# Ten of 39 slot tiles turned by DMA instead of TensorE, with a new order of the work before the first expert product

## The chip, the cores and the metric

The kernel runs on the 8 cores of one Trainium2 chip. Each core works on one batch entry of 2048 tokens by itself. The metric is the device time in microseconds (us) of the slowest core.

## The reference

```
x   = layernorm(x + rwkv_attention(x))            # x: 8 x 2048 x 1024
x   = layernorm(x + moe(x))

moe(x): logits = x @ W_router.T + b_router        # 8 experts
        w      = softmax(logits), kept only for the top 2 experts of a token
        out    = sum over e of w[e] * (x @ W_experts[e].T + b_experts[e])
```

The attention has k, v and r products, a decaying scan over the tokens of k*v, a sigmoid gate by r, and an output product. Only the two chosen experts of a token matter, so the kernel computes only these.

## The kernel before

**Attention.** Forty units (`UNITS`, one chunk of tokens times 128 of the channels each) make v, k and r by TensorE (L377), with ScalarE and VectorE behind it. The last unit is number NF+15. In between, and after them, 16 token tiles of 128 rows go through the output product `omm(i)` (L398), the residual and statistics `norm(i)` on VectorE (L694), `apply(i)` on ScalarE (L1055, which writes the normalised tile X1), a transposition `otr(i)` (L411), its copy out of PSUM `x1t(i)` on ScalarE (L1068) and the router product `ort(i)` (L426). The tiles 8 to 12 (`SQ`) get their variance from a ScalarE pass over the squares. SyncE loads the residual rows and stores each X1 tile to HBM (`keep`).

**Routing.** VectorE finds the top two experts (`top2`), TensorE sums ranks (`rank`, L435), VectorE makes places (`slots`), one-hot planes (`onehots`) and, after a TensorE product (`inverse`, L451), the index tables (`tables`). The work is done twice: group 0 for tokens 0 to 1023, group 1 for the rest. Group 0 feeds slot tiles 0 to 8, group 1 the slot tiles 9 to 38.

**Expert stage.** There are 39 slot tiles of 128 gathered rows each, all of one expert. For slot tile j:

- `gather(j)` (GpSimd, L286): an indirect DMA reads 128 rows of x1_d into one of NG = 4 buffers `xg`. It waits until the buffer has been turned.
- `turn(j)` (TensorE, L463): eight 128x128 transpositions from `xg` into PSUM (`psX`), issued behind `fmm(j-2)`.
- `xcopy(j)` (ScalarE, L1074): PSUM to one of NX = 2 buffers `xsT`, behind `ysb(j-2)`.
- `fmm(j)` (TensorE, L490): 16 products of 512 columns with the expert's weights. The expert's column is read from SBUF into a register just ahead (L476).
- `ysb(j)` (ScalarE, L1080) casts to one of three buffers `yb`, and `scatter(j)` (GpSimd, L293) writes the rows to `y_d` by an indirect DMA.

Every engine works its own list in the order written. GpSimd's list is gathers 0 to 5, then scatter(j) followed by gather(j+6). Ahead of them it has issued the expert weights (L266), the last of them after the last unit. SyncE has nothing to do between `keep` and `load(0)`. Bias products (`bias`, L524) stand behind fmm(9) to fmm(16) and fmm(18) to fmm(22), and gate transpositions (`gtr`, L513) behind fmm(8) and fmm(17). Group 1's `rank` stands inside fmm(3) and its `inverse` inside fmm(6).

**End.** `load(i)` (SyncE, L1211) reads two y rows per token, `combine(i)` (VectorE, L928 and L930) adds them for tiles 0 to 12, `final` (ScalarE) normalises and SyncE stores. Load(0) waits for scatters 0 to 22 and load(8) for scatters 0 to 32. Tiles 13 to 15 are summed on TensorE (`finish`, L550) after GpSimd has waited for all scatters and loaded their rows (L356).

Of the kernel before, what the change touches and what calls it, by code (L numbers as in the profile page):

```python
# [15 lines left out]
DC = 8  # L16
NE = 8
# [12 lines left out]
NF = len(FIRST)  # L30
# [5 lines left out]
ATILES = 23  # L36
CTILES = 33
HI = ((0, ATILES), (EARLY, NT - EARLY))
NG = 4
NX = 2  # L40
WARM = 30
SQ = range(8, 13)
TOB = (2, 0, 1)
# [10 lines left out]
def build_nc():  # L54
# [17 lines left out]
    with ExitStack() as outer:  # L72
# [3 lines left out]
        def sem(name):  # L76
            return outer.enter_context(nc.semaphore(name))
# [111 lines left out]
        d_gb = [sem(f"d_gb{i}") for i in range(3)]  # L189
        d_gt = [sem(f"d_gt{i}") for i in range(TC, TT)]  # L190
        d_out = [sem(f"d_out{i}") for i in range(ND)]
        d_outT = sem("d_outT")

        iota_done, consts_done = sem("iota_done"), sem("consts_done")
        lam_done, decay_done = sem("lam_done"), sem("decay_done")
# [59 lines left out]
        def _(g):  # L255
# [20 lines left out]
            def gather(j):  # L276
                if j == 0:
                    g.wait_ge(inv_done, 1)
                    g.wait_ge(attn_done, NU)
                    g.wait_ge(d_x1A, 16 * TA)  # L280
                if j == EARLY:
                    g.wait_ge(inv_done, 2)
                    g.wait_ge(d_x1B, 16 * TB)
                if j >= NG:
                    g.wait_ge(pe_tr, j - NG + 1)
                g.indirect_dma_start(  # L286
                    out=xg[j % NG][:], out_offset=None, in_=x1_d[0:(TA if j < EARLY else TT) * 128, :],
                    in_offset=bass.IndirectOffsetOnAxis(ap=gi[:, j:j + 1], axis=0),
                    bounds_check=tokens, oob_is_err=False).then_inc(d_xg[j % NG], 16)

# [68 lines left out]
        def _(t):  # L359
# [21 lines left out]
            def omm(i):  # L381

                c = [k for k, (t0, nt) in enumerate(CHUNKS) if t0 <= i < t0 + nt][0]
                ps = psY if i < TC else pr[(1, 2, 0)[i - TC]]
                if i == 0:
                    t.wait_ge(d_wo, 16)
                elif i < TC:
                    t.wait_ge(y_done, i)
                elif i < TC + 2:
                    t.wait_ge(v_ev, NU)  # L390
                    t.wait_ge(kv_done, NU)
                    t.wait_ge(r_ev, NU)
                else:
                    t.wait_ge(y_done, TC)
                for dc in range(DC):
                    t.wait_ge(attn_done, UNITS.index((c, dc)) + 1)
                    for h in range(2):
                        ins = t.matmul(ps[:, h * 512:(h + 1) * 512],  # L398
                                       X1[:, i * 1024 + dc * 128:i * 1024 + (dc + 1) * 128],
                                       wob[:, dc * 1024 + h * 512:dc * 1024 + (h + 1) * 512],  # L400
                                       start=(dc == 0), stop=(dc == DC - 1))
                ins.then_inc(pe_y, 1)
# [51 lines left out]

            def turn(j):

                t.wait_ge(d_xg[j % NG], 16 * (j // NG + 1))
                if j < 2:
                    t.wait_ge(y_done, TT - 1)
                else:  # L460
                    t.wait_ge(xsT_ev, j - 1)
                for dc in range(DC):
                    ins = t.transpose(psX[j % 2][:, dc * 128:(dc + 1) * 128],  # L463
                                      xg[j % NG][:, dc * 128:(dc + 1) * 128], ident[:])
                ins.then_inc(pe_tr, 1)

            def fmm(j):

                if j == 0:
                    for e in range(NE):  # L470
                        t.wait_ge(d_we[e], 16 * DC)
                    t.wait_ge(te_done, 1)
                if j == EARLY:
                    t.wait_ge(te_done, 2)
                k = 0 if j < EARLY else 1
                t.load(te_reg, te[j:j + 1, k:k + 1])  # L476
                col = t.snap(te_reg, min_val=0, max_val=7 * 1024)
                t.wait_ge(xsT_ev, j + 1)
                if j < 2:
                    t.wait_ge(y_done, (TT - 2, TT)[j])  # L480
                else:
                    t.wait_ge(yb_ev, j - 1)
                ps = pr[(j + 1) % 2]
                for dc in range(DC):
                    if dc == 4 and j == 3:
                        rank(1)
                    if dc == 4 and j == 6:
                        inverse(1)
                    for h in range(2):
                        ins = t.matmul(ps[:, h * 512:(h + 1) * 512], xsT[j % NX][:, dc * 128:(dc + 1) * 128],  # L490
                                       W[dc][:, bass.ds(col + 512 if h else col, 512)],
                                       start=(dc == 0), stop=(dc == DC - 1))
                ins.then_inc(pe_fm, 1)

                for v in (col, col + 512):
                    for dc in range(DC):
                        t.free_register(t.to_reg(v * 2 + (W0 + dc * 16384)))
                    t.free_register(t.to_reg(v * 2))
                t.free_register(t.to_reg(col + 512))
                t.free_register(t.to_reg(col))  # L500
# [27 lines left out]
            def total(i):  # L528

                t.wait_ge(gT_ev, 2)  # L530
                if i == TC:
                    t.wait_ge(xsT_ev, NT)
                else:
                    t.wait_ge(yb_ev, NT - 2 + i - TC)
                ps = pr[TOB[i - TC]]
                for h in range(2):
                    hs = slice(h * 512, (h + 1) * 512)
                    t.matmul(ps[:, hs], ident[:], X1[:, i * 1024 + h * 512:i * 1024 + (h + 1) * 512],
                             start=True, stop=False)
                    t.matmul(ps[:, hs], gT[:, i % 8 * 128:(i % 8 + 1) * 128], bexb[:, hs], start=False, stop=False)  # L540
# [63 lines left out]
            inverse(0)  # L604
            unit(NF + 15, (2,))
            omm(12)
            otr(11)
            omm(13)
            ort(11)
            otr(12)  # L610
            omm(14)
            ort(12)
            omm(15)
            otr(13)
            turn(0)
            ort(13)
            turn(1)
            otr(14)
            for j in range(NT):
                fmm(j)  # L620
                if j + 2 < NT:
                    turn(j + 2)
                if j == 0:
                    ort(14)
                    otr(15)
                if j == 1:
                    ort(15)
                if j in (8, 17):
                    gtr((j - 8) // 9)
                if 9 <= j < 17:  # L630
                    bias(j - 9)
                if 18 <= j < 18 + TC - 8:
                    bias(j - 10)
# [377 lines left out]
        def _(s):  # L1011
# [36 lines left out]
            def scale_shift(i, mv, neg, rs, nm):  # L1048
# [3 lines left out]
                step(s.activation(out=rs[:, i:i + 1], in_=lnv[:, i:i + 1], func=AF.Exp, scale=-0.5))  # L1052
                step(s.activation(out=nm[:, i:i + 1], in_=neg[:, i:i + 1], func=AF.Identity, scale=rs[:, i:i + 1]))

            def apply(i):  # L1055
                s.wait_ge(ln_done, i + 1)
                if i in SQ:
                    step(s.activation(out=X1[:, i * 1024:(i + 1) * 1024], in_=xr[i % 3][:], func=AF.Square,
                                      bias=neg1[:, i:i + 1], accum_out=mv1[:, 2 * i + 1:2 * i + 2]))
                scale_shift(i, mv1, neg1, rs1, nm1)  # L1060
                s.activation(out=X1[:, i * 1024:(i + 1) * 1024], in_=xr[i % 3][:], func=AF.Identity,
                             scale=rs1[:, i:i + 1], bias=nm1[:, i:i + 1]).then_inc(x1_done, 1)
# [5 lines left out]
                s.copy(out=x1T[:], in_=psT[:, :]).then_inc(x1T_ev, 1)  # L1068

            def xcopy(j):  # L1070
                s.wait_ge(pe_tr, j + 1)
                if j >= NX:
                    s.wait_ge(pe_fm, j - NX + 1)
                s.copy(out=xsT[j % NX][:], in_=psX[j % 2][:, :]).then_inc(xsT_ev, 1)  # L1074

            def ysb(j):
                s.wait_ge(pe_fm, j + 1)
# [72 lines left out]
            rgate(NF + 14)  # L1150
            vcopy(NF + 15)
            x1t(10)
            apply(11)
            rgate(NF + 15)
            x1t(11)
            apply(12)
            x1t(12)
            apply(13)
            x1t(13)
            apply(14)  # L1160
            xcopy(0)
            apply(15)
            xcopy(1)
            x1t(14)
            for j in range(NT):
                ysb(j)
                if j + 2 < NT:
                    xcopy(j + 2)
                if j == 0:
                    x1t(15)  # L1170
                if j == 6:
                    ex(1)
                if j in (8, 17):
                    gtc((j - 8) // 9)
                if j in FINALS:
                    final2(FINALS[j])
# [6 lines left out]
        def _(sy):  # L1183
# [17 lines left out]
            sy.wait_ge(x1_done, TT)  # L1201
            for i in range(TA, TT):
                keep(i)

            def load(i):
                if i in (0, TA):
# [78 lines left out]
```

## Time and profile before

| | |
|---|---|
| time, median of 3 runs | 465.16 us (465.04 to 466.07) |
| the profiled execution | 465.1 us |
| its span on the slowest core, core 0 | 463.6 us |
| spans of the eight cores | 457.6 to 463.6 us |
| mean granted TensorE clock, core 0 | 0.964 |
| TensorE matmuls busy, core 0 | 419.9 us (91%) |
| VectorE / ScalarE / GpSimd busy | 265.7 / 242.8 / 143.6 us |

The span runs from the first to the last instruction of a core. The granted clock is a share of full speed. Matmuls overlap one another by the pipeline, so a group's busy time in the timeline is somewhat longer than the step from its start to the next group's start.

### The profile page before, as it was taken

Reading aid. Unit: us, or ns where it says so; the run is one execution under the profiler, and the core shown is the slowest. Engines: PE = TensorE matmul, PEld = TensorE weight load, DVE = VectorE, ACT = ScalarE, POOL = GpSimd, SP = SyncE. Lnnn points to the kernel's source line nnn. Section 1 sums busy time; section 2 is a strip of 40 time slices with the busy share of each in tenths; the row PEclk is TensorE's granted clock in tenths of the full one; section 3 lists DMA queues with packets and bytes.
Section 4 is the critical chain, followed back from the end, with each engine's and each line's share of the span. In section 5 each row is a group of like instructions: output and inputs, shape, how many; then the busy total and the mean of one; then the engine's idle time right before and its main releaser. Section 6 shows DMA issues by size and latency. Waiting matters only on the chain.

```text
span 463.6 us, 8931 instructions; the slowest of 8 cores (457.6 to 463.6 us)
## 1 busy us (share of the span) xinstructions
PE 419.9 (91%) x2502; PEld 219.1 (47%) x2543; DVE 265.7 (57%) x553; ACT 242.8 (52%) x388; POOL 143.6 (31%) x204
## 2 busy tenths in 40 slices
PE   8769999999999999998996789979999999999841
PEld 3326555555555555554553435534444445555310
DVE  0337776776768667677785505612322218995683
ACT  1225545445536565566466454434445434879456
POOL 8991000000150010013234114255444445543220
PEclk9979999999999999999998979999999999999966
DMA  7999999994099995656989663153332348686876
GB/s 101 161 163 169 164 156 161 190 170 71 1 183 199 219 225 174 138 116 107 174 174 173 192 226 117 70 158 105 113 106 86 122 130 297 218 278 156 305 251 247
DMA packets 32700, 76.13 MB, mean 164 GB/s; under 512 B 5508, under 2 KB 7556, under 8 KB 32656
## 3 DMA queue, kind: packets, MB, share of 16 engines
q0 software_dynamic: 23440, 47.76, 54.6%
q1 hardware_dynamic: 9216, 27.80, 18.2%
q8 instruction: 25, 0.41, 0.4%
q14 instruction: 19, 0.16, 0.1%
HBM read 85.80 MB, written 22.81 MB: 234 GB/s over the span
## 4 chain that ended last, share of the span: by engine, by line
PE 75%; DMA 8%; issue 5%; ACT 5%; DVE 4%; POOL 1%; SPq 0%; ACTq 0%; DVEq 0%; POOLq 0%
PE psP L377 31%; PE pr L490 24%; PE psY L398 10%; DMA W<-xh 4%; PE psX L463 3%; DMA gb<-y_d 3%; PE pr L398 2%; PE psT L411 2%; PE psB L524 1%; POOL W L257 1%; DMA xg<-x_d,gi 1%; PE psR L426 1%; POOL W L262 1%; DMA y_d<-yb,ri 1%; ACT x1T L1068 1%
## 5 line engine op out<-in xcount | busy, mean ns | idle before, releaser
L377 PE MATMUL psP<-W 128*128 128x384 bf16 (+1 forms) x953 | 172.3, 340 | 7.5 <-DMA W<-xh 6.1
L490 PE MATMUL pr<-W,xsT 128*128 x604 | 142.3, 383 | 5.7 <-issue 3.6
L377 PEld LDWEIGHTS psP<-W 128*128 128x128 bf16 x960 | 93.4, 99 | 80.7 <-issue 12.4
L490 PEld LDWEIGHTS pr<-W,xsT 128*128 128x128 bf16 x624 | 59.6, 98 | 76.6 <-issue 15.3
L266 POOL DMA_DIRECT2D W<-we x64 | 34.3, 664 | 183.5 <-PE psP L377 183.3
L1080 ACT CAST yb<-pr 128x1024 bf16<-128x1024 f32 x39 | 39.4, 1011 | 77.3 <-PE pr L490 53.6
L293 POOL DMA_INDIRECT y_d<-yb,ri x39 | 40.2, 1031 | 86.0 <-ACT yb L1080 65.3
L1043 ACT ACTIVATE th<-psP 128x384 f32<-128x384 f32 (+1 forms) x40 | 20.4, 510 | 86.7 <-PE psP L377 86.7
L286 POOL DMA_INDIRECT xg<-x_d,gi x39 | 41.1, 1055 | 28.3 <-issue 13.9
L398 PE MATMUL psY<-wob,X 128*128 128x512 bf16 x196 | 45.2, 379 | 0.6
L656 DVE TENSOR_TENSOR X<-psB,X 128x512 bf16<-128x512 f32 x13 | 9.0, 692 | 55.2 <-PE psR L524 55.2
L1074 ACT COPY xsT<-psX 128x1024 bf16<-128x1024 bf16 x39 | 39.6, 1016 | 1.2 <-PE psX L463 1.2
L656 DVE TENSOR_TENSOR X<-th,kv 128x384 bf16<-128x384 f32 (+1 forms) x40 | 23.4, 585 | 25.2 <-ACT th L1046 23.5
L656 DVE TENSOR_TENSOR kv<-psP,vb 128x384 f32<-128x384 f32 (+1 forms) x40 | 23.4, 584 | 21.4 <-PE psP L377 17.4
L675 DVE TENSOR_TENSOR_SCAN st<-dcol,carry,kv 128x384 f32<-128x384 f32 x32 | 32.6, 1019 | 1.8 <-DVE kv L656 0.4
L398 PEld LDWEIGHTS psY<-wob,X 128*128 128x128 bf16 x208 | 20.0, 98 | 22.1
L1045 ACT ACTIVATE th<-th,one 128x384 f32<-128x384 f32 (+1 forms) x40 | 25.5, 637 | 4.0 <-ACT th L1043 0.4
L1035 ACT ACTIVATE vb<-psP 128x384 bf16<-128x384 f32 (+1 forms) x40 | 19.9, 497 | 12.4 <-PE psP L377 12.4
L679 DVE SCALAR_TENSOR_TENSOR kv<-kv,eucol,st 128x384 f32<-128x384 f32 (+1 forms) x40 | 25.5, 637 | 1.1 <-issue 0.2
L463 PEld LDWEIGHTS psX<-ident,xg 128*128 128x128 bf16 x312 | 20.5, 98 | 10.5 <-issue 2.0
L463 PE MATMUL psX<-ident,xg 128*128 128x128 bf16 x312 | 23.8, 219 | 1.6 <-DMA xg<-x_d,gi 1.6
L1046 ACT ACTIVATE th<-th 128x384 f32<-128x384 f32 (+1 forms) x40 | 21.8, 544 | 4.0 <-ACT th L1045 0.4
(181 smaller groups left out, 374.6 us busy)
## 6 DMA issues: line engine op xcount, KB each, us to landing
W<-we POOLq DMA_DIRECT2D x64, 256.0 KB, 20.5
xr<-xt SPq DMA_DIRECT2D x16, 512.0 KB, 8.1
W<-wp POOLq DMA_DIRECT2D x24, 256.0 KB, 28.2
gb<-y_d SPq DMA_DIRECT2D x9, 512.0 KB
x_d<-X SPq DMA_DIRECT2D x16, 256.0 KB, 4.1
out<-z SPq DMA_DIRECT2D x7, 512.0 KB, 4.8
W<-xh POOLq DMA_DIRECT2D x16, 192.0 KB, 36.6
out<-X SPq DMA_DIRECT2D x6, 512.0 KB, 4.2
```

The source lines that it names most:

```text
L266: g.dma_start(out=W[dc][:, e * 1024:(e + 1) * 1024], in_=we[e, dc * 128:(dc + 1) * 128, :]).then_inc(d_we[e], 16)
L286: g.indirect_dma_start(out=xg[j % NG][:], out_offset=None, in_=x1_d[0:(TA if j < EARLY else TT) * 128, :], in_offset=bass.IndirectOffsetOn ...
L293: g.indirect_dma_start(out=y_d, out_offset=bass.IndirectOffsetOnAxis(ap=ri[:, j:j + 1], axis=0), in_=yb[j % 3][:], in_offset=None, bounds_ ...
L377: ins = t.matmul(psP[n % 4][:, 0:CHUNKS[c][1] * 128], wcol(ec, kind, dc), xcol(c, dc), start=(dc == 0), stop=(dc == DC - 1))
L398: ins = t.matmul(ps[:, h * 512:(h + 1) * 512], X1[:, i * 1024 + dc * 128:i * 1024 + (dc + 1) * 128], wob[:, dc * 1024 + h * 512:dc * 1024 ...
L463: ins = t.transpose(psX[j % 2][:, dc * 128:(dc + 1) * 128], xg[j % NG][:, dc * 128:(dc + 1) * 128], ident[:])
L490: ins = t.matmul(ps[:, h * 512:(h + 1) * 512], xsT[j % NX][:, dc * 128:(dc + 1) * 128], W[dc][:, bass.ds(col + 512 if h else col, 512)], s ...
L656: return v.tensor_tensor(out=o, in0=a, in1=b, op=op)
L675: step(v.tensor_tensor_scan(out=st[:, 1:n + 1], data0=bass.AP(dcol, ec, [[DC, 128], [0, n]]), data1=k, initial=first, op0=ALU.mult, op1=AL ...
L679: step(v.scalar_tensor_tensor(out=k, in0=k, scalar=eucol[:, ec:ec + 1], in1=st[:, 0:n], op0=ALU.mult, op1=ALU.add))
L1074: s.copy(out=xsT[j % NX][:], in_=psX[j % 2][:, :]).then_inc(xsT_ev, 1)
L1080: s.copy(out=yb[j % 3][:], in_=pr[(j + 1) % 2][:, :]).then_inc(yb_ev, 1)
```

## The change

- Slot tiles 12 to 21 (`BYDMA`) are no longer turned by TensorE and copied by ScalarE. SyncE issues a transposing DMA from `xg` to `xsT` for each, after the gather has landed and fmm(j-3) is done. fmm(j) waits for it.
- NG goes from 4 to 3 and NX from 2 to 3. So GpSimd issues gathers 0 to 4 at first and gather(j+5) behind scatter(j). Where the buffer's old content is turned by DMA, the gather waits for that DMA.
- Before the first expert product: `omm(13)` stands ahead of `otr(11)`; `ort(14)` and `otr(15)`, which stood behind fmm(0), stand ahead of it, and `ort(15)` stands inside it; the register load for fmm(0) stands ahead of `otr(14)`. On ScalarE the squares of tile 11 stand ahead of the last gate's `rgate`, and xcopy(0) ahead of `apply(14)`, followed by x1t(14), xcopy(1), apply(15), x1t(15).
- Group 1's `rank` moves into fmm(2) and its `inverse` into fmm(5).

```diff
@@ -36,8 +36,10 @@
 ATILES = 23
 CTILES = 33
 HI = ((0, ATILES), (EARLY, NT - EARLY))
-NG = 4
-NX = 2
+NG = 3
+NX = 3
+BYDMA = range(12, 22)
+TURNS = [j for j in range(NT) if j not in BYDMA]
 WARM = 30
 SQ = range(8, 13)
 TOB = (2, 0, 1)
...
@@ -281,8 +283,10 @@
                 if j == EARLY:
                     g.wait_ge(inv_done, 2)
                     g.wait_ge(d_x1B, 16 * TB)
-                if j >= NG:
-                    g.wait_ge(pe_tr, j - NG + 1)
+                if j - NG in BYDMA:
+                    g.wait_ge(d_turn[j % 3], 16 * ((j - NG - BYDMA[0]) // 3 + 1))
+                elif j >= NG:
+                    g.wait_ge(pe_tr, TURNS.index(j - NG) + 1)
                 g.indirect_dma_start(
                     out=xg[j % NG][:], out_offset=None, in_=x1_d[0:(TA if j < EARLY else TT) * 128, :],
                     in_offset=bass.IndirectOffsetOnAxis(ap=gi[:, j:j + 1], axis=0),
...
@@ -454,37 +458,47 @@
 
             def turn(j):
 
+                n = TURNS.index(j)
                 t.wait_ge(d_xg[j % NG], 16 * (j // NG + 1))
-                if j < 2:
+                if n < 2:
                     t.wait_ge(y_done, TT - 1)
                 else:
-                    t.wait_ge(xsT_ev, j - 1)
+                    t.wait_ge(xsT_ev, n - 1)
                 for dc in range(DC):
-                    ins = t.transpose(psX[j % 2][:, dc * 128:(dc + 1) * 128],
+                    ins = t.transpose(psX[n % 2][:, dc * 128:(dc + 1) * 128],
                                       xg[j % NG][:, dc * 128:(dc + 1) * 128], ident[:])
                 ins.then_inc(pe_tr, 1)
 
-            def fmm(j):
+            def expert(j):
 
                 if j == 0:
-                    for e in range(NE):
-                        t.wait_ge(d_we[e], 16 * DC)
                     t.wait_ge(te_done, 1)
                 if j == EARLY:
                     t.wait_ge(te_done, 2)
                 k = 0 if j < EARLY else 1
                 t.load(te_reg, te[j:j + 1, k:k + 1])
-                col = t.snap(te_reg, min_val=0, max_val=7 * 1024)
-                t.wait_ge(xsT_ev, j + 1)
+                return t.snap(te_reg, min_val=0, max_val=7 * 1024)
+
+            def fmm(j, col):
+
+                if j == 0:
+                    for e in range(NE):
+                        t.wait_ge(d_we[e], 16 * DC)
+                if j in BYDMA:
+                    t.wait_ge(d_turn[j % 3], 16 * ((j - BYDMA[0]) // 3 + 1))
+                else:
+                    t.wait_ge(xsT_ev, TURNS.index(j) + 1)
                 if j < 2:
                     t.wait_ge(y_done, (TT - 2, TT)[j])
                 else:
                     t.wait_ge(yb_ev, j - 1)
                 ps = pr[(j + 1) % 2]
                 for dc in range(DC):
-                    if dc == 4 and j == 3:
+                    if dc == 4 and j == 0:
+                        ort(15)
+                    if dc == 2 and j == 2:
                         rank(1)
-                    if dc == 4 and j == 6:
+                    if dc == 2 and j == 5:
                         inverse(1)
                     for h in range(2):
                         ins = t.matmul(ps[:, h * 512:(h + 1) * 512], xsT[j % NX][:, dc * 128:(dc + 1) * 128],
...
@@ -604,27 +618,25 @@
             inverse(0)
             unit(NF + 15, (2,))
             omm(12)
+            omm(13)
             otr(11)
-            omm(13)
+            omm(14)
             ort(11)
             otr(12)
-            omm(14)
+            omm(15)
             ort(12)
-            omm(15)
             otr(13)
             turn(0)
             ort(13)
+            first = expert(0)
+            otr(14)
             turn(1)
-            otr(14)
+            ort(14)
+            otr(15)
             for j in range(NT):
-                fmm(j)
-                if j + 2 < NT:
+                fmm(j, expert(j) if j else first)
+                if j + 2 in TURNS:
                     turn(j + 2)
-                if j == 0:
-                    ort(14)
-                    otr(15)
-                if j == 1:
-                    ort(15)
                 if j in (8, 17):
                     gtr((j - 8) // 9)
                 if 9 <= j < 17:
...
@@ -1052,11 +1064,24 @@
                 step(s.activation(out=rs[:, i:i + 1], in_=lnv[:, i:i + 1], func=AF.Exp, scale=-0.5))
                 step(s.activation(out=nm[:, i:i + 1], in_=neg[:, i:i + 1], func=AF.Identity, scale=rs[:, i:i + 1]))
 
+            sq_step = {}
+
+            def squares(i):
+
+                nonlocal nstep
+                s.wait_ge(ln_done, i + 1)
+                nstep += 1
+                sq_step[i] = nstep
+                s.activation(out=X1[:, i * 1024:(i + 1) * 1024], in_=xr[i % 3][:], func=AF.Square,
+                             bias=neg1[:, i:i + 1], accum_out=mv1[:, 2 * i + 1:2 * i + 2]).then_inc(act_step, 1)
+
             def apply(i):
-                s.wait_ge(ln_done, i + 1)
                 if i in SQ:
-                    step(s.activation(out=X1[:, i * 1024:(i + 1) * 1024], in_=xr[i % 3][:], func=AF.Square,
-                                      bias=neg1[:, i:i + 1], accum_out=mv1[:, 2 * i + 1:2 * i + 2]))
+                    if i != 11:
+                        squares(i)
+                    s.wait_ge(act_step, sq_step[i])
+                else:
+                    s.wait_ge(ln_done, i + 1)
                 scale_shift(i, mv1, neg1, rs1, nm1)
                 s.activation(out=X1[:, i * 1024:(i + 1) * 1024], in_=xr[i % 3][:], func=AF.Identity,
                              scale=rs1[:, i:i + 1], bias=nm1[:, i:i + 1]).then_inc(x1_done, 1)
...
@@ -1068,10 +1093,11 @@
                 s.copy(out=x1T[:], in_=psT[:, :]).then_inc(x1T_ev, 1)
 
             def xcopy(j):
-                s.wait_ge(pe_tr, j + 1)
+                n = TURNS.index(j)
+                s.wait_ge(pe_tr, n + 1)
                 if j >= NX:
                     s.wait_ge(pe_fm, j - NX + 1)
-                s.copy(out=xsT[j % NX][:], in_=psX[j % 2][:, :]).then_inc(xsT_ev, 1)
+                s.copy(out=xsT[j % NX][:], in_=psX[n % 2][:, :]).then_inc(xsT_ev, 1)
 
             def ysb(j):
                 s.wait_ge(pe_fm, j + 1)
...
@@ -1150,24 +1176,24 @@
             rgate(NF + 14)
             vcopy(NF + 15)
             x1t(10)
+            squares(11)
+            rgate(NF + 15)
             apply(11)
-            rgate(NF + 15)
+            apply(12)
             x1t(11)
-            apply(12)
+            apply(13)
             x1t(12)
-            apply(13)
             x1t(13)
+            xcopy(0)
             apply(14)
-            xcopy(0)
+            x1t(14)
+            xcopy(1)
             apply(15)
-            xcopy(1)
-            x1t(14)
+            x1t(15)
             for j in range(NT):
                 ysb(j)
-                if j + 2 < NT:
+                if j + 2 in TURNS:
                     xcopy(j + 2)
-                if j == 0:
-                    x1t(15)
                 if j == 6:
                     ex(1)
                 if j in (8, 17):
...
@@ -1201,6 +1227,12 @@
             sy.wait_ge(x1_done, TT)
             for i in range(TA, TT):
                 keep(i)
+
+            for j in BYDMA:
+                sy.wait_ge(d_xg[j % NG], 16 * (j // NG + 1))
+                sy.wait_ge(pe_fm, j - NX + 1)
+                sy.dma_start_transpose(out=xsT[j % NX][:].rearrange("p (c r) -> p c r", c=DC),
+                                       in_=xg[j % NG][:]).then_inc(d_turn[j % 3], 16)
 
             def load(i):
                 if i in (0, TA):
```

## Rows read from the trace of the kernel before

**Rows 1.** The page: busy time per engine; shares of the chain.
```profile
PE 419.9 (91%) x2502; PEld 219.1 (47%) x2543; DVE 265.7 (57%) x553; ACT 242.8 (52%) x388; POOL 143.6 (31%) x204
...
PE 75%; DMA 8%; issue 5%; ACT 5%; DVE 4%; POOL 1%; SPq 0%; ACTq 0%; DVEq 0%; POOLq 0%
```

**Rows 2.** Chain of waits by time: start, length, what.
```profile
248.23 4.24 issue
...
266.74 1.56 issue
...
301.08 3.54 DMA xg<-x_d,gi
```

**Rows 3.** Timeline of TensorE: start, length, line, operation, idle before.
```profile
265.81 0.93 PE L411 MATMUL psT<-ident,X 128*128 128x128 bf16 x8 [1.48 <-ACT X L1061]
268.30 5.60 PE L490 MATMUL pr<-W,xsT 128*128 x15 [1.56 <-issue]
...
275.41 3.70 PE L490 MATMUL pr<-W,xsT 128*128 x15 [0.42 <-issue]
...
299.67 3.62 PE L490 MATMUL pr<-W,xsT 128*128 x16
...
305.81 3.70 PE L490 MATMUL pr<-W,xsT 128*128 x15 [0.34 <-issue]
...
332.90 0.61 PE L463 MATMUL psX<-ident,xg 128*128 128x128 bf16 x8
333.45 0.39 PE L524 MATMUL psB<-bexb,gT 8*128 8x512 bf16 x1
...
333.98 3.63 PE L490 MATMUL pr<-W,xsT 128*128 x15
337.44 0.61 PE L463 MATMUL psX<-ident,xg 128*128 128x128 bf16 x8
```

**Rows 4.** DMA, 240 to 270 us, 40 slices; software queue.
```profile
DMA  9999657999999999899989999999730005605605
...
q0 software_dynamic: 1842, 4.04, 68.7%
```

**Rows 5.** Timeline of ScalarE, 263 to 266 us.
```profile
263.24 0.30 ACT L1050 ACTIVATE lnv<-mv,eps 128x1 f32<-128x1 f32 x1
...
264.31 1.24 ACT L1061 ACTIVATE X<-xr,nm,rs 128x1024 bf16<-128x1024 f32 x1
265.46 0.99 ACT L1074 COPY xsT<-psX 128x1024 bf16<-128x1024 bf16 x1
```

**Rows 6.** Timeline of GpSimd: gathers 0 and 38, scatter 33.
```profile
248.20 1.08 POOL L286 DMA_INDIRECT xg<-x_d,gi  x1 [3.23 <-issue]
...
418.62 1.09 POOL L286 DMA_INDIRECT xg<-x_d,gi  x1 [0.30 <-issue]
421.24 1.01 POOL L293 DMA_INDIRECT y_d<-yb,ri  x1 [1.53 <-ACT yb L1080]
```

**Rows 7.** Windows: busy per engine, granted clock, DMA share, GB/s.
```profile
320.00:365.00 45.00, 44.42 (x259) 21.32 (x263) 11.59 (x18) 19.74 (x21) 20.35 (x20) 1.00 0.35 109
426.00:430.00 4.00, 3.95 (x26) 2.05 (x24) 3.58 (x6) 3.07 (x4) 0.98 (x1) 1.00 1.00 266
```

**Rows 8.** DMA issues: KB each, median us from issue to landing.
```profile
x_d<-X SPq DMA_DIRECT2D x16, 256.0 KB, 4.1
...
td_sb<-td SPq DMA_DIRECT2D x1, 4.0 KB, 1.6
```

**Rows 9.** Timelines of ScalarE, TensorE and VectorE at the end.
```profile
432.29 1.01 ACT L1080 CAST yb<-pr 128x1024 bf16<-128x1024 f32 x1 [3.13 <-DMA y_d<-yb,ri]
...
434.66 3.70 PE L490 MATMUL pr<-W,xsT 128*128 x16 [1.27 <-ACT xsT L1074]
...
448.88 5.19 PE L550 MATMUL pr<-W,mix 128*128 128x512 bf16 x12 [6.79 <-DMA W<-y_d]
...
455.18 0.70 DVE L689 BATCH_NORM_STATS2 bns<-pr 128x6 f32<-128x512 f32 x1
```

More of the change, by code:

```diff
@@ L191, in build_nc @@
         d_out = [sem(f"d_out{i}") for i in range(ND)]
-        d_outT = sem("d_outT")
+        d_outT, d_turn = sem("d_outT"), [sem(f"d_turn{i}") for i in range(3)]
         iota_done, consts_done = sem("iota_done"), sem("consts_done")
@@ L531, in total @@
                 if i == TC:
-                    t.wait_ge(xsT_ev, NT)
+                    t.wait_ge(xsT_ev, len(TURNS))
                 else:
```

## The prediction

> **What bounds the kernel now.** I read the page first. TensorE is busy for 91% of the span and holds 75% of the chain that ended last, so what is taken off TensorE in the expert stage should show, as long as what replaces it is ready [rows 1]. Then I read the chain in order of time. It has three places where TensorE does no work: 4.24 us of idling at 248.23, 1.56 us ahead of fmm(0), and the gather of slot tile 9, which is issued only at 301.08 [rows 2]. The timeline of TensorE gives the prices around them, the queue view of the DMA engines shows how full they are when the first gathers are waiting, and the timelines of ScalarE and GpSimd show what turns and gathers depend on. The end of the span I read from the three timelines in the last group.
>
> The sum is made against the profiled execution: span 463.6 us, 465.1 us by its own clock, which is the median of the runs shown (465.16) to within 0.1 us.
>
> **The ten turns.** In the expert stage with bias products one slot tile takes 337.44 - 332.90 = 4.54 us [rows 3]. The turn takes 333.45 - 332.90 = 0.55 us from its start to the start of the bias product behind it, and 0.45 us of that is the eight transpositions (0.61 busy, less the overlap of some 0.16 us in the pipeline). The ten removed turns stand behind fmm(10) to fmm(19), nine with a bias product and one with a gate transposition beside them, so TensorE is not left with nothing between two products. The register load ahead of fmm must be hidden under the products before it, since the bias product is followed by fmm after 333.98 - 333.45 = 0.53 us, about the length of its two halves; I take it to stay hidden. Removed: 10 x 0.45 to 0.55, I take 0.47, 4.7 us. The ten copies on ScalarE (0.99 us each [rows 5]) go too, and are worth nothing, because ScalarE waits for TensorE there.
>
> What hides the new transfers: turn j by DMA may begin when fmm(j-3) is done and must have landed at the end of fmm(j-1), so it has two tiles, about 2 x 4.07 = 8.1 us. The steady cycle allows a little more: turn, fmm, turn of the tile three later. At the old pace three tiles are 13.6 us, less 3.45 for the product and about 0.3 for the two hand-overs, so a transfer T of 9.9 us would be exactly as slow as before. The other cycle is turn, gather into the freed `xg`, turn. A gather takes 3.54 us from its issue and 0.3 us more to be used [rows 2], which allows T of up to 13.6 - 3.8 = 9.8 us. Both limits nearly coincide. SyncE has nothing else queued behind these waits but load(0), which needs scatter 22. GpSimd's gather(j+3) waits for turn j with scatter(j-1) and later ones behind it, which costs nothing while T is under 8.
>
> The trace of before has no transposing DMA, so T is bounded by the nearest rows. Below: the store of an X1 tile, also 256 KB, 4.1 us from issue to landing, and a faster landing would gain nothing more. Above: eight small transfers of one 128x128 block each, one after the other at the landing time of the smallest transfer, 8 x 1.6 = 12.8 us [rows 8]. The DMA engines are busy for 0.35 of this stretch [rows 7] with one gather and one scatter per tile, so a third 256 KB transfer brings them to about 0.55 even at the shorter period. I take T at 5 us, nearest to the row of equal size, and so wholly hidden. The Trainium skill ("VectorE: DVE Perf Modes", The three transpose paths) gives 1309 ns for one 128x128 bf16 transposition by DMA, against 390 ns on TensorE; eight in series would be an estimated 10.5 us and just past the limit. Its page "DMA: Bandwidth & Descriptors" (Latency and other measured facts) gives 261 GB/s for a DMA transposition, which for 256 KB would be an estimated 1.0 us plus the completion, well hidden. No row here decides between them.
>
> **The head.** Taken by TensorE and ScalarE alone, the new order is much faster. Squares ahead of the last gate, omm(13) ahead of otr(11) and the tile 12 chain starting 2 us sooner remove most of the 4.24 us of idling, and TensorE would reach turn(0) at about 256.3 instead of 262.0. But turn(0) needs gather(0). It is issued at 248.20 [rows 6], behind the last ten expert weight transfers, and the DMA engines are at 9 tenths or more in nearly every slice until 261.75, where they fall to 7, 3 and 0 [rows 4]. I read this as gather(0) landing at about 261.5. The change removes no byte ahead of it. So turn(0) waits, and now ScalarE waits with it, because xcopy(0) stands ahead of apply(14). From 261.5 the new chain to fmm(0) is: turn(0) 0.93 (the price of eight transpositions on a slowed clock [rows 3]), xcopy(0) 1.1, apply(14) 265.55 - 263.24 = 2.3 [rows 5], hand-over 0.25, otr(14) 0.93, x1t(14) 1.1, xcopy(1) 0.9, apply(15) 2.2, hand-over 0.25, otr(15) 0.93. That is 10.9 us, or 9.5 if the three transpositions run at full clock (0.45). The middle puts fmm(0) at 271.7, against 268.30 before: 3.4 us late.
>
> Three things give it back. Behind fmm(0) there is only turn(2): 275.41 - (268.30 + 5.60) - 0.45 = 1.06 us saved [rows 3]. The statistics of group 1 start inside fmm(0), `rank` and `inverse` each run one tile sooner, and gather(9) is issued behind scatter(5) at about 301, with fmm(7) ending near 305: fmm(8) no longer waits. Before, fmm(7) to fmm(8) took 6.14 us where 3.45 + 0.45 was due, so 2.24 us. The step from fmm(8) to fmm(9) had about 0.8 us too much, from the crowd of gathers on GpSimd, which also goes. Sum: 1.06 + 2.24 + 0.8 - 3.4 = 0.7 us gained. With the two ends of the chain it is 0 to 1.4.
>
> **The end.** All of it follows the slot tiles and moves with them: load(0) follows scatter 22 and load(8) scatter 32. What does not is the last gather. Before, gather(38) is issued behind scatter(32) at 418.62; with three buffers it stands behind scatter(33), issued at 421.24 [rows 6], so at about 422.6, into DMA engines that are at a share of 1.00 with loads [rows 7]. Scatter(33), just ahead of it, lands only at 432.2, as ysb(36) shows, which waits for it [rows 9]. So gather(38) lands near 433, and turn(38), due at 429.3 and ahead of fmm(37) on TensorE, waits. fmm(38) then begins at 433 + 0.5 + 3.45 = 437.0 instead of 434.66: 2.3 us late. On core 0 part of this is covered, since `finish` ends at 454.07 and the statistics of tile 15 start at 455.18 [rows 9]. Bounds: 0 (all covered) and 3 us; I take 1.3 us lost. The other gathers of the last third have one tile less of lead too, but land in time by the old spacing.
>
> Sum: 465.1 - 4.7 - 0.7 + 1.3 = 461.0 us.
>
> **Rivals.**
> A. *The forecast*, 461.0, own range 459 to 463. Chance 0.45.
> B. *The first gather is not bound by the weights.* If it lands by 257, the new order gives its whole gain: fmm(0) at about 266.3, 2 us early instead of 3.4 late. Then 461.0 - 5.4 = 455.6. For it: the four gathers need only 1 MB and were issued 13 us ahead. Against it: the full DMA slices [rows 4]. Chance 0.15.
> C. *The turning DMA is slower than its cover.* Its place is the wait of fmm(12) to fmm(21) on the transfer; it decides from T = 9.9 us. At T = 12.8 the period is (12.8 + 3.45 + 0.3) / 3 = 5.5 us, so 10 x (5.5 - 4.54) = 9.8 us lost where 4.7 was gained: 465.1 + 9.8 - 0.7 + 1.3 = 475.5. For it: the trace holds no row of such a transfer, and its pieces may be far smaller than the rows that the other transfers move. Against it: the engines are two thirds idle. By the 10.5 us of the Trainium skill's page named above this would be an estimated 468, the same side. Chance 0.22.
> D. *The gain is given back.* The head costs its worst (0), the turns give 4.5, and the late last gather costs 3 us and takes DMA time from the loads that bound VectorE, another 1 us: 465.1 - 4.5 + 4 = 464.6. For it: the full engines at the end. Against it: the slack of `finish` on core 0. Chance 0.15.
> The remaining 0.03 is for a change that leaves the ten tiles' time as it is.
>
> **How the numbers follow.** The likeliest case gives 461.0. The range 455.5 to 467 holds A, B and D and the edge of C, and leaves out most of C. Within 0.2% (0.9 us, about what a measurement of this kernel can tell from no change) lies part of D: 0.06. Faster by more: A, B and the rest of D, 0.72. Slower: C, 0.22.
>
> **What would show it.** In the changed profile: the period between fmm(12) and fmm(21) at 4.0 to 4.1 us with no wait on a transfer (C: waits on `xsT` by DMA at L490, period over 4.5). Turn(0) waits for the DMA `xg` at about 261.5 and fmm(0) starts at 271 to 272 (B: 266 to 267). fmm(7) to fmm(8) 3.9 us. Turn(38) waits for `xg` by 2 to 4 us. The prediction is wrong if T is over 8 us, if fmm(0) starts before 268, or if the end gives back more than 3 us.

## The result: 1.0% slower, with every gain of the turns in place

The changed kernel takes 470.49 us (median of 13 runs, 467.77 to 506.98), the kernel before 465.96 us in the same series. Runs in a slower state, with one die at a lower clock or over 1.5% above the fastest of the same kernel, such as the 506.98, are left out of the ratios here and below. The ratio is 1.0096 (95% interval 1.0075 to 1.0118). The forecast was 461.0, with a range of 455.5 to 467.

The page of the changed kernel, slowest core (core 7), first line and chain:

```profile
span 469.7 us, 8792 instructions; the slowest of 8 cores (460.5 to 469.7 us)
...
PE 70%; DMA 14%; ACT 7%; issue 5%; POOL 3%; DVE 0%; ACTq 0%; POOLq 0%; DVEq 0%
```

TensorE's part of the chain fell from 75 to 70% and DMA's rose from 8 to 14% [rows 1]. The chain in order of time (start, length, what) has the three pieces behind that:

```profile
245.45 16.72 DMA xg<-x_d,gi
262.41 1.03 PE psX L468 x8
...
400.60 8.69 DMA xg<-x_d,gi
409.53 0.61 PE psX L468 x8
...
424.82 9.17 DMA xg<-x_d,gi
434.23 0.61 PE psX L468 x8
```

All three are gathers on which a turn waits. The first belongs to turn(0), the others to turn(33) and turn(38). Before, the chain had one gather in the expert stage, of 3.54 us [rows 2].

To see where the time went I took from the traces the start of the first weight load of chosen products, and the steps between them (us, one profiled execution of each kernel, mean over its eight cores):

| kernel | fmm(0) starts | fmm(0) to (9) | (9) to (22) | (22) to (31) | (31) to (38) | (38) to end | time, ratio to before |
|---|---|---|---|---|---|---|---|
| before | 266.7 | 42.7 | 59.1 | 35.9 | 27.6 | 29.2 | 1 |
| changed | 272.2 | 39.1 | 54.6 | 36.3 | 33.5 | 28.8 | 1.0096 |
| three gather buffers alone | 266.7 | 41.9 | 59.0 | 35.8 | 32.9 | 29.1 | 1.0188 |
| DMA turns alone, four buffers | 267.1 | 42.4 | 54.8 | 35.9 | 27.3 | 29.4 | 0.9918 |
| new head alone | 270.0 | 39.1 | 59.4 | 36.1 | 27.9 | 28.8 | 0.9986 |
| changed, four buffers | 272.0 | 39.1 | 54.6 | 35.9 | 27.4 | 28.8 | 0.9906 |
| shorter lead at the end only | 267.0 | 42.4 | 59.2 | 35.9 | 33.7 | 29.0 | 1.0239 |
| changed, gather first | 271.5 | 39.4 | 55.4 | 35.9 | 27.8 | 29.0 | 0.9964 |
| halved loads, four buffers | 267.0 | 42.4 | 59.2 | 35.8 | 27.0 | 29.5 | 1.0006 |
| halved loads, three buffers | 266.9 | 42.7 | 59.1 | 35.8 | 29.5 | 29.5 | 1.0019 |
| third head, ten turns | 263.9 | 40.5 | 54.6 | 35.9 | 27.5 | 29.1 | 0.9769 |
| third head, twelve turns | 263.6 | 40.6 | 54.2 | 35.9 | 27.3 | 29.1 | 0.9759 |
| third head, twelve turns, gather first | 263.7 | 40.1 | 54.2 | 35.9 | 27.6 | 29.4 | 0.9783 |

Read the row of the changed kernel: fmm(0) 5.5 us late, of which 3.6 are given back by fmm(9); 4.5 us won in the turned tiles; 5.9 us lost in the last seven tiles.

The table holds means, and the metric takes the slowest core. The last seven tiles take 26.9 to 28.5 us on the cores of the kernel before, and 29.3 to 36.4 us on those of the changed kernel. A loss that falls so unevenly costs more in the time than in the mean.

**The turned tiles.** Timeline of TensorE in the changed kernel, two turned tiles:

```profile
329.76 0.39 PE L538 MATMUL psB<-bexb,gT 8*128 8x512 bf16 x1
329.99 0.37 PE L538 MATMUL psR<-bexb,gT 8*128 8x512 bf16 x1
330.30 3.63 PE L504 MATMUL pr<-W,xsT 128*128 x16
333.86 0.39 PE L538 MATMUL psB<-bexb,gT 8*128 8x512 bf16 x1
334.08 0.37 PE L538 MATMUL psR<-bexb,gT 8*128 8x512 bf16 x1
334.39 3.63 PE L504 MATMUL pr<-W,xsT 128*128 x16
```

The period is 334.39 - 330.30 = 4.09 us, against 4.54 before [rows 3], with no wait on a transfer. The line of the transposing DMA (its time on SyncE's queue, and the landing), and the queues from 316 to 360 us, which hold all ten (queue, packets, MB, share of the 16 engines):

```profile
L1234 SPq DMA_TRANSPOSE xsT<-xg x10: 1217/1217/1317, 317.2 to 354.5; - x10
...
DMA to landing us min/median/max: 3.6/3.8/5.2
```

```profile
DMA packets 12279, 8.21 MB, mean 187 GB/s; under 512 B 10926, under 2 KB 10926, under 8 KB 12275
...
q0 software_dynamic: 1715, 5.53, 42.3%
q1 hardware_dynamic: 10560, 2.62, 31.5%
```

T, the time from issue to landing, is 3.8 us, well inside the 8.1 of cover. The windows of the same core (core 7) before, then changed, give the price in DMA time (the last three columns are granted clock, DMA share, GB/s):

```profile
325.00:357.00 32.00, 32.00 (x190) 15.19 (x189) 7.73 (x12) 14.59 (x16) 14.23 (x14) 1.00 0.36 116
```

```profile
325.00:357.00 32.00, 32.00 (x148) 12.71 (x147) 9.02 (x14) 9.00 (x9) 15.80 (x16) 1.00 0.76 191
```

**The head.** Timelines of the changed kernel, TensorE, then ScalarE:

```profile
262.41 1.01 PE L468 MATMUL psX<-ident,xg 128*128 128x128 bf16 x8 [6.53 <-DMA xg<-x_d,gi]
...
267.00 1.01 PE L415 MATMUL psT<-ident,X 128*128 128x128 bf16 x8 [3.38 <-ACT X L1086]
...
272.55 1.01 PE L415 MATMUL psT<-ident,X 128*128 128x128 bf16 x8 [2.88 <-ACT X L1086]
273.86 3.57 PE L504 MATMUL pr<-W,xsT 128*128 x8 [0.30 <-issue]
```

```profile
263.52 1.01 ACT L1100 COPY xsT<-psX 128x1024 bf16<-128x1024 bf16 x1 [6.48 <-PE psX L468]
264.43 0.30 ACT L1062 ACTIVATE lnv<-mv,eps 128x1 f32<-128x1 f32 x1
```

TensorE and ScalarE both stand for 6.5 us until gather(0) lands, and apply(14) (from 264.43) can start only behind xcopy(0).

**The end.** TensorE in the changed kernel around turn(33) and turn(38):

```profile
403.93 3.64 PE L504 MATMUL pr<-W,xsT 128*128 x16
409.53 0.61 PE L468 MATMUL psX<-ident,xg 128*128 128x128 bf16 x8 [1.96 <-DMA xg<-x_d,gi]
410.62 5.42 PE L504 MATMUL pr<-W,xsT 128*128 x16 [0.49 <-issue]
415.88 0.61 PE L468 MATMUL psX<-ident,xg 128*128 128x128 bf16 x8
416.33 3.62 PE L504 MATMUL pr<-W,xsT 128*128 x16
...
428.13 3.68 PE L504 MATMUL pr<-W,xsT 128*128 x16
434.23 0.61 PE L468 MATMUL psX<-ident,xg 128*128 128x128 bf16 x8 [2.42 <-DMA xg<-x_d,gi]
435.40 4.87 PE L504 MATMUL pr<-W,xsT 128*128 x14 [0.56 <-issue]
```

From product to product 3.9 us is due; here it is 6.69 at 403.93 and 5.71 at 410.62. The second of these waits for nothing: its products take 5.42 us instead of 3.6, at a lower granted clock after the idle time, as the windows below show (0.76 and 0.68, then 1.00 again). A wait of 2.8 us so costs 4.6 on this core. That second step is long on cores 4, 5 and 7 (5.6 to 5.7 us, mean granted clock 0.69 to 0.70) and 4.0 us at full clock on the other five. Behind the wait for gather(38) the product of fmm(37) meets the lower clock on seven cores (0.66 to 0.74): it takes 4.3 to 5.1 us there, and 3.4 on core 6. The first three windows show what the gather, issued at 400.60, stood among (core 7, changed):

```profile
400.00:404.00 4.00, 4.00 (x27) 2.04 (x24) 3.69 (x7) 3.72 (x7) 3.19 (x4) 1.00 0.97 247
404.00:408.00 4.00, 3.57 (x18) 1.46 (x15) 2.93 (x8) 3.15 (x4) 1.81 (x2) 1.00 1.03 295
408.00:412.00 4.00, 1.98 (x13) 1.09 (x14) 3.58 (x7) 2.03 (x2) 1.47 (x3) 0.94 1.00 402
...
410.00:413.00 3.00, 2.51 (x11) 0.99 (x9) 2.75 (x5) 1.01 (x1) 1.05 (x2) 0.76 0.85 342
413.00:416.00 3.00, 3.00 (x13) 1.22 (x12) 2.73 (x4) 0.00 (x0) 0.98 (x1) 0.68 0.26 94
416.00:419.00 3.00, 3.00 (x22) 1.59 (x20) 2.77 (x4) 2.62 (x5) 1.01 (x1) 1.00 0.00 0
```

Why these two gathers? ScalarE, then GpSimd, on the same core:

```profile
396.39 1.24 ACT L1125 ACTIVATE z<-z,nm,rs 128x1024 f32<-128x1024 f32 x1
397.54 0.99 ACT L1106 CAST yb<-pr 128x1024 bf16<-128x1024 f32 x1
...
399.31 1.02 POOL L297 DMA_INDIRECT y_d<-yb,ri  x1 [2.84 <-ACT yb L1106]
400.60 1.02 POOL L290 DMA_INDIRECT xg<-x_d,gi  x1 [0.27 <-issue]
```

Before ysb(28) (397.54) ScalarE normalises two finished output tiles, and the same before ysb(33). Scatter(28) and gather(33) stand behind that. So gather(33) is issued 7.0 us before the end of fmm(31), where it is due (400.60 against 403.93 + 3.64), and gather(38) likewise. On all eight cores gather(38) has 6.9 or 7.0 us, and on seven so has gather(33). Gather(32) has 8.2 to 8.7 us on these seven, and nothing waits for it. That the pass takes the difference is read from the order of the instructions; no run moved it. In the kernel before, with four buffers, gathers 33 and 38 have 10.4 us or more.

### The profile page after: what moved, and what is told of

It is laid out like the page before. It is cut to its first block, busy times and chain, and to the rows that moved or that the text cites. A ratio compares the mean times of both kernels' runs of the same rounds, so it can differ in the third digit from the quotient of the medians.

```text
span 469.7 us, 8792 instructions; the slowest of 8 cores (460.5 to 469.7 us)
## 1 busy us (share of the span) xinstructions
PE 421.1 (90%) x2463; PEld 214.8 (46%) x2463; DVE 266.1 (57%) x553; ACT 234.5 (50%) x378; POOL 146.9 (31%) x204
## 4 chain that ended last, share of the span: by engine, by line
PE 70%; DMA 14%; ACT 7%; issue 5%; POOL 3%; DVE 0%; ACTq 0%; POOLq 0%; DVEq 0%
PE psP L381 31%; PE pr L504 24%; PE psY L402 9%; DMA xg<-x_d,gi 7%; DMA W<-xh 4%; PE psX L468 2%; DMA W<-y_d 2%; PE psT L415 1%; PE psB L538 1%; ACT X L1086 1%; ACT yb L1106 1%; POOL W L259 1%; ACT x1T L1093 1%; POOL W L268 1%; POOL W L264 1%
## 5 line engine op out<-in xcount | busy, mean ns | idle before, releaser
L504 PE MATMUL pr<-W,xsT 128*128 x624 | 147.5, 390 | 1.8 <-issue 1.8
L1106 ACT CAST yb<-pr 128x1024 bf16<-128x1024 f32 x39 | 39.4, 1011 | 88.2 <-PE pr L504 85.2
L297 POOL DMA_INDIRECT y_d<-yb,ri x39 | 43.5, 1116 | 87.0 <-ACT yb L1106 81.2
L290 POOL DMA_INDIRECT xg<-x_d,gi x39 | 41.2, 1056 | 30.1 <-PE psX L468 19.5
L402 PE MATMUL psY<-wob,X 128*128 128x512 bf16 x208 | 47.0, 379 | 0.0
L1100 ACT COPY xsT<-psX 128x1024 bf16<-128x1024 bf16 x29 | 29.5, 1018 | 8.0 <-PE psX L468 8.0
L468 PE MATMUL psX<-ident,xg 128*128 128x128 bf16 x232 | 18.5, 225 | 10.9 <-DMA xg<-x_d,gi 10.9
L468 PEld LDWEIGHTS psX<-ident,xg 128*128 128x128 bf16 x232 | 15.8, 101 | 18.1 <-issue 12.4
```

Source lines behind the costliest of these rows:

```text
L290: g.indirect_dma_start(out=xg[j % NG][:], out_offset=None, in_=x1_d[0:(TA if j < EARLY else TT) * 128, :], in_offset=bass.IndirectOffsetOn ...
L297: g.indirect_dma_start(out=y_d, out_offset=bass.IndirectOffsetOnAxis(ap=ri[:, j:j + 1], axis=0), in_=yb[j % 3][:], in_offset=None, bounds_ ...
L402: ins = t.matmul(ps[:, h * 512:(h + 1) * 512], X1[:, i * 1024 + dc * 128:i * 1024 + (dc + 1) * 128], wob[:, dc * 1024 + h * 512:dc * 1024 ...
L468: ins = t.transpose(psX[n % 2][:, dc * 128:(dc + 1) * 128], xg[j % NG][:, dc * 128:(dc + 1) * 128], ident[:])
L1100: s.copy(out=xsT[j % NX][:], in_=psX[n % 2][:, :]).then_inc(xsT_ev, 1)
L1106: s.copy(out=yb[j % 3][:], in_=pr[(j + 1) % 2][:, :]).then_inc(yb_ev, 1)
```

## The experiments

**Three gather buffers alone.** The kernel before with one edit.

```diff
-NG = 4
+NG = 3
```

> The kernel before with three buffers of gathered rows instead of four, and nothing else. Theory 1 (the lead of the gathers is what was lost at the end): the last third waits for gathers as in the changed kernel, 5 us or more slower than before (470 to 473 us against 465 to 466). Theory 2 (the transposing DMAs or the new order before the first expert product do the harm): within 1.5 us of before.

Measured: 473.63 us, ratio 1.0188 (1.0143 to 1.0232). The step from fmm(31) to fmm(38) grew from 27.6 to 32.9 us, and nothing ahead of it grew. TensorE on core 1 of this kernel:

```profile
412.30 0.61 PE L463 MATMUL psX<-ident,xg 128*128 128x128 bf16 x8 [1.72 <-DMA xg<-x_d,gi]
413.45 3.70 PE L490 MATMUL pr<-W,xsT 128*128 x16 [0.54 <-issue]
433.93 0.61 PE L463 MATMUL psX<-ident,xg 128*128 128x128 bf16 x8 [1.03 <-DMA xg<-x_d,gi]
435.62 4.67 PE L490 MATMUL pr<-W,xsT 128*128 x13 [1.08 <-issue]
```

Turns 33 and 38 wait for the same two gathers without any transposing DMA, and their lead is again 6.9 to 7.1 us on every core. Theory 1 holds. The step grows by 5.3 us in the mean of the cores and by 8.7 us on core 5, the slowest of this execution; the time of the slowest core grows by 8.8 us by the ratio.

**The changed kernel with four gather buffers.** The third buffer of turned rows is placed in the front of `mix`, which is free from the group 1 `inverse` to load(2). The waits are set to match.

```diff
-NG = 3
+NG = 4
+PLACE = [(2, 0, 1)[(j - BYDMA[0]) % 3] if j in BYDMA else j % 2 for j in range(NT)]
...
+        xsT = [osb(f"xsT{i}", [128, 1024], BF16) for i in range(2)] + [mix[:, 0:1024]]
```

> The changed kernel with four buffers of gathered rows: the third buffer of turned rows lies in the free front of mix and is used only by slot tiles 12 to 21. Theory 1: the waits for gathers in the last third go, 5 to 6 us faster than the changed kernel, so 464 to 466 us, about level with before, since the head still costs 1 to 2 us and the turns give 4. Theory 2 (turns or head do the harm): 469 to 471 us as the changed kernel.

Measured: 461.85 us, 0.9906 (0.9880 to 0.9932), better than expected, and 8.6 us less than the changed kernel. The last seven tiles are back at 27.4 us.

**The DMA turns alone** (four buffers, old head; the edit is the one above on the turns' part of the change).

> The kernel before with the ten transposing DMAs alone: four buffers of gathered rows, old order before the first expert product. Theory 1: about 4 us faster than before (461 to 462.5 us), the turns' own gain. Theory 2a (the turns' DMA traffic gives the gain back): within 1 us of before. Theory 2b (a faster expert stage only brings the loads and the last gathers into a fuller DMA): under 2 us faster.

Measured: 461.63 us, 0.9918 (0.9876 to 0.9961), 3.8 us less than before by the ratio. The step from fmm(9) to fmm(22) is 54.8 us against 59.1, 4.3 us, and the last seven tiles take 27.3. Theory 2a falls. Theory 2b (under 2 us) is unlikely: the interval leaves 1.8 to 5.8 us.

**The new head alone** (`BYDMA` empty, NG = 4, NX = 2).

```diff
-NG = 3
-NX = 3
-BYDMA = range(12, 22)
+NG = 4
+NX = 2
+BYDMA = range(0)
```

> The kernel before with the new order before the first expert product alone, no transposing DMA, four and two buffers. Theory H1 (ScalarE standing at xcopy(0) behind the first gather costs more than the rest of the new order gives back): fmm(0) starts 4 to 6 us later than before, slot tile 9 about 1.5 us later, and the time is 1 to 3 us longer. Theory H2 (the prediction's sum): 0.7 us faster.

Measured: 465.17 us, 0.9986 (0.9953 to 1.0019). fmm(0) starts 3.3 us later, and slot tile 9 is 0.3 us earlier. H1's price is not there, H2's gain lies inside the interval: the new head is worth nothing that can be told. The three parts alone multiply to 1.0188 x 0.9918 x 0.9986 = 1.0090, against 1.0096 for the whole.

**A shorter lead at the end only.** The kernel before with its four buffers, but gathers 32 to 38 issued a tile later.

```diff
-                while ng < min(NT if j >= HELD else EARLY, j + NG + 3):
+                while ng < min(NT if j >= HELD else EARLY, j + NG + (3 if j < 26 else 2)):
```

> The kernel before, four buffers of gathered rows kept, but from scatter(26) on the gathers are issued one tile later (gather(j+5) behind scatter(j) instead of gather(j+6)). Theory 1 (what is lost is the lead, and only at the end, where the loads fill the DMA engines): fmm(31) to fmm(38) takes 32 to 33.5 us instead of 27.6, and the time is 1.4 to 2.2% longer, as with three buffers throughout. Theory 2 (the wait for a free buffer itself, or the many tiles before, do it): within 0.3% of before.

Measured: 476.96 us, 1.0239 (1.0207 to 1.0270), and 33.7 us from fmm(31) to fmm(38), both slightly more than theory 1 expected. No buffer has to go to lose the time. A later issue of the last seven gathers is enough; their leads are those of three buffers (6.9 to 7.2 us for 33 and 38).

**The changed kernel, gather ahead of scatter.**

```diff
+                if j > HELD and ng < min(NT, j + NG + 3):
+                    gather(ng)
+                    ng += 1
                 scatter(j)
```

> The changed kernel, with gather(j+5) issued ahead of scatter(j) instead of behind it, from j = 6 on: about 2.3 us more lead for each gather (1.0 for the cast, 1.3 for the scatter's issue), 1.3 us less for each scatter. Theory 1 (lead): fmm(31) to fmm(38) falls from 33.5 us to 29 to 31, and the time by 3 to 5 us against the changed kernel, to 465 to 467. Theory 2 (not the lead): as the changed kernel, 469 to 471.

Measured: 464.75 us, 0.9964 (0.9933 to 0.9996), some 6 us less than the changed kernel. Gathers 33 and 38 now have 10.1 us of lead or more instead of 7.0, and the last tiles take 27.8 us with three buffers. The turned tiles pay 0.8 us for it (55.4 against 54.6). Theory 2 is out, and theory 1's numbers were too timid.

**Halved loads, four buffers and three.** Only the first of the two y rows is loaded for tiles 0 to 12, and `combine` adds it twice, so this part of the output is wrong.

```diff
-                sy.dma_start(out=gb[i % 3][:, :], in_=rows(i))
+                sy.dma_start(out=gb[i % 3][:, 0:1024],
+                             in_=bass.AP(y_d.tensor, (i * 128 + 1) * 2048, [[2048, 128], [1, 1024]]))
```

> The kernel before, but the loads of tiles 0 to 12 read only the first of each token's two rows (256 KB instead of 512 KB), and combine adds that row twice: this part of the output is left wrong. It is the partner of the next run. Both theories: faster than before by 0 to 8 us, since VectorE waits less for the loads.

Measured: 467.08 us, 1.0006 (0.9976 to 1.0036). No gain, where 0 to 8 us were expected: with four buffers the loads' bytes do not bound the time.

> The same halved loads, with three buffers of gathered rows. Theory 1a (a gather is late because the loads stand in the same DMA engines): the loss of 8.8 us that three buffers cost with full loads falls to 0 to 3 us against the partner. Theory 1b (the gathers are late for another reason: GpSimd's list, the scatters, the stores): the loss stays at 6 us or more.

Measured: 467.73 us, 1.0019 (0.9999 to 1.0039). With full loads three buffers cost 1.9%, with halved loads 0.1%. The last seven tiles take 29.5 us instead of 32.9 (partner 27.0). The end does not absorb this rest of 2.5 us, but the profiled execution was the longest of its 13 (472.45 us); over all runs the cores' spans are 1.1 us longer than the partner's in the mean. Gathers 33 and 38 still have only some 7 us of lead (6.3 to 7.5), but gather(38) lands in 5.8 to 6.7 us on cores 0 to 3, where it took 8.0 to 9.2 with full loads (cores 4 to 6, three buffers alone). A gather is late because the loads fill the engines that it needs: 1a holds.

**A third head.** Four buffers, ten DMA turns. The two turns stand last, and ScalarE does apply(14) and x1t(14) before it waits for the gather. `otr(15)` goes behind fmm(0), `ort(15)` into fmm(1), `rank` into fmm(3) and `inverse` into fmm(6).

```diff
             otr(13)
-            turn(0)
             ort(13)
-            first = expert(0)
             otr(14)
-            turn(1)
             ort(14)
-            otr(15)
+            turn(0)
+            first = expert(0)
+            turn(1)
...
             x1t(13)
-            xcopy(0)
             apply(14)
             x1t(14)
+            xcopy(0)
             xcopy(1)
```

> Four buffers, the ten transposing DMAs, and a third order of the head: the one of the changed kernel up to ort(13), then otr(14) and ort(14) ahead of turn(0) and turn(1), apply(14) and x1t(14) ahead of xcopy(0), and otr(15) behind fmm(0), ort(15) inside fmm(1), rank inside fmm(3), inverse inside fmm(6). Theory H1 (ScalarE stood idle at xcopy(0) until gather(0) landed, with apply(14) and apply(15) behind it): fmm(0) starts at 264 to 266 instead of 272, slot tile 9 is 3 to 6 us earlier than in the changed kernel, and the time is 456 to 459 us. Theory H2 (fmm(0) is bound by something else, such as the last residual load): fmm(0) at 268 or later, 460 to 462 us.

Measured: 456.29 us, 0.9769 (0.9724 to 0.9814). Timeline of TensorE on core 5:

```profile
257.86 0.34 PE L432 MATMUL psR<-wrt_sb,x1T 128*128 128x8 bf16 x8 [1.30 <-ACT x1T L1096]
261.25 1.01 PE L417 MATMUL psT<-ident,X 128*128 128x128 bf16 x8 [3.05 <-ACT X L1089]
263.57 0.36 PE L432 MATMUL psR<-wrt_sb,x1T 128*128 128x8 bf16 x8 [1.30 <-ACT x1T L1096]
263.80 2.08 PE L470 MATMUL psX<-ident,xg 128*128 128x128 bf16 x16
266.37 5.03 PE L506 MATMUL pr<-W,xsT 128*128 x16 [0.48 <-ACT xsT L1103]
```

On no core does turn(0) still wait for the gather: TensorE stands for 3.05 and 1.30 us behind ScalarE's apply(14) and x1t(14) instead, and both turns run in one piece. fmm(0) starts at 263.9 in the mean, 8.1 us ahead of the same kernel with the changed head, and fmm(9) 6.6 us ahead, both a little beyond what H1 expected. H1 holds against H2. The orders on ScalarE and on TensorE were changed together, so the share of each is not shown.

**Twelve turns.** `BYDMA = range(10, 22)` in the run above.

> The run above with slot tiles 10 and 11 turned by DMA too, twelve in all. A turn takes 3.8 us from issue to landing and has two tiles of cover: 0.9 us faster than the run above. If the DMA engines are too full right behind gather(9): no gain or a wait at fmm(10).

Measured: 455.58 us, 0.9759 (0.9719 to 0.9800). The step from fmm(9) to fmm(22) shrank by 0.4 us, where 0.9 was expected. In the time it cannot be told from the run above.

**Twelve turns, gather first.**

> The kernel with twelve DMA turns and the third head order, with gather(j+6) issued ahead of scatter(j) from j = 6 on. With four buffers the lead is already enough, so Theory 1 expects no gain from fmm(31) to fmm(38) (within 0.5 us) and at most 1 us of the whole time lost or won, since each scatter is issued 1.3 us later; a gain over 1.5 us would say that gathers were still late in the fastest kernel.

Measured: 455.28 us, 0.9783 (0.9758 to 0.9809), no difference that can be told, as theory 1 said. The kernels of the third head, at 0.976 to 0.978, are the ones to keep.

## Why the prediction was wrong

- **The ten turns: right, 4.7 us forecast, 4.3 to 4.5 measured.** The period of 4.0 to 4.1 us came as written (4.09), TensorE waits for no turn, and T is 3.8 us where 5 was taken. Rival C (T over 9.9 us) is out. A turn of 256 KB takes 0.315 x 44 / 10 = 1.39 us of all engines, some 189 GB/s. Of the two figures from the Trainium skill, the 261 GB/s of "DMA: Bandwidth & Descriptors" (Latency and other measured facts) is the nearer, though the trace shows less. Eight serial blocks, an estimate from "VectorE: DVE Perf Modes" (The three transpose paths), would have been 10.5 us, and the trace disagrees with its 3.8.
- **The DMA share was mis-sized:** 0.55 forecast, 0.76 measured. The prediction priced the third transfer like a gather or a scatter of the same bytes. A turn takes 1.39 us of all engines against their 0.89, in 1056 packets, all under 512 bytes.
- **The head: the mechanism was right, the balance a little off.** Turn(0) waits for gather(0) until 262.41 (261.5 forecast), fmm(0) starts at 272.2 in the mean (271.7 forecast for core 0, which shows 273.6). Given back by fmm(9): 3.6 us (4.1 forecast). One part of that was too large: fmm(7) to fmm(8) was to fall to 3.9 us and fell from 5.8 to 4.8 in the mean. Alone the head gives 0.3 us at fmm(9) and nothing measurable in the time, where 0.7 was forecast. Rival B, that the first gather is early, is out by the wait itself.
- **The end is the step that failed.** The prediction put 1.3 us on it, with 3 as its bound; the fourth buffer, put back, is worth 8.6 us (470.49 against 461.85), and its loss alone costs 8.8 by the ratio. More than 3 us was the prediction's own sign of being wrong. Three things were wrong in that term.
  - *The other gathers.* Gather(38) was seen late, and that came: the step from fmm(36) to fmm(37) is 7.3 us on core 7. But the others of the last third were said to "land in time by the old spacing". Gather(33), issued at 400.60, is used only at 409.53, 8.9 us later. The lead could have been worked out from the timelines of before: a gather issued some 3.3 us after the end of fmm(j) and due at the end of fmm(j+3) has 3 x 3.9 - 3.3 = 8.4 us, and behind ScalarE's pass over two output tiles only 7.0. The kernel before already shows a gather that took 9.2 us to land (gather(34) on core 6, at DMA shares of 0.68 to 1.04), unharmed with its lead of 10.8 us.
  - *The price of idling.* It was taken at its length alone. TensorE's clock adds some 1.7 us in the product behind the wait for gather(33) on three of eight cores, and 0.9 to 1.7 us behind that for gather(38) on seven.
  - *One core for eight.* The sum was made on core 0. The cores lose unequally, and the slowest decides.
- **The slack of `finish` on core 0** was taken for a cover. The chain of the changed kernel ends on that path on core 7 (`DMA W<-y_d`, 7.25 us), so little of the loss was covered. Rival D had the late last gather and nothing of gather(33), and its 4 us are half of what the end lost.

## What to carry to other kernels

A buffer taken from a prefetch is priced by the lead it leaves in the fullest stretch of the DMA engines, not by the mean. Work out that lead in microseconds for each transfer, with whatever else the engines ahead of its issue have to do, and set it against the longest landing at a share near 1.00. On an engine that works in order, put nothing that others need behind an instruction that waits for a transfer of unknown arrival; the same work ordered around that wait was worth 1.2% here by the times and 1.4% by the ratios. When parts of a change pull in different directions, run each alone.

## What the runs showed of the hardware

- A transposing DMA of 128x1024 bf16 between SBUF buffers: 1.22 us on SyncE's queue, 3.8 us to landing (3.6 to 5.2), 1.39 us of all 16 DMA engines, against 0.423 x 44 / 21 = 0.89 us for a gather or scatter of the same bytes.
- A gather that lands in about 3.5 us in the middle of the expert stage takes up to 9.2 us where loads and stores hold the engines at a share near 1.00 (0.97 to 1.03 around gather(33); 0.80, then 1.06, behind the issue of gather(38) at 424.82).
- After TensorE had waited for one gather (1.96 and 0.49 us idle around the turn, core 7), the 16 products of a slot tile took 5.42 us instead of 3.6, with a granted clock of 0.76 and 0.68 in those windows: part of them at the lower of the two levels, 1.2 GHz.
